# Preparing the first one-hots of a pair's selected tiles one chunk earlier in a two-layer graph kernel

**Profiler page.** One profiled execution on the slowest core, in us unless ns is written; L12 is line 12 of the kernel. 1 busy time (PEld: TensorE's weight loads), 2 busy tenths in 40 slices (PEclk: granted clock), 3 DMA queues, 4 the chain that ended last, 5 costly groups with the idle time before them and its releaser, 6 DMA issues. The chain is left out here.

```text
span 2613.8 us, 47710 instructions
## 1 busy us (share of the span) xinstructions
PE 2119.0 (81%) x13270; PEld 1646.8 (63%) x13271; DVE 1527.0 (58%) x3250; ACT 692.1 (26%) x1175; POOL 1543.9 (59%) x1693
## 2 busy tenths in 40 slices
PE   4766676767676668588898988989889899999997
PEld 3766676766676667345555555555555444999996
DVE  5433344334433446676666666666666788677776
ACT  3211111111111114421111111111111576344444
POOL 6777777777777772777766766666675000950002
PEclk9989888888888889578898989989899899999998
DMA  4222222222222223644433334333343785244442
GB/s 108 73 65 71 71 63 73 71 63 71 72 64 71 63 59 93 201 150 140 134 121 121 123 133 134 120 120 123 126 141 115 260 306 190 98 147 147 154 146 82
DMA packets 133157, 306.23 MB, mean 117 GB/s; under 512 B 34875, under 2 KB 83812, under 8 KB 115296
## 3 DMA queue, kind: packets, MB, share of 16 engines
q1 hardware_dynamic: 77040, 155.43, 18.2%
q0 software_dynamic: 47936, 98.17, 14.4%
q10 hardware_dynamic: 8112, 51.91, 5.0%
HBM read 241.95 MB, written 63.42 MB: 117 GB/s over the span
## 5 line engine op out<-in xcount | busy, mean ns | idle before, releaser
L770 POOL DMA_INDIRECT G<-in_x,srcT x782 | 746.0, 954 | 246.2 <-issue 180.1
L785 POOL DMA_INDIRECT G<-btab,srcT x716 | 675.5, 943 | 347.5 <-issue 197.6
L869 PE MATMUL PS<-BIG,G 128*128 128x192 f32 x1564 | 355.2, 380 | 268.4 <-PEq L36 268.4
L992 PE MATMUL PS<-BIG,ACC 128*128 128x384 bf16 x2112 | 412.2, 356 | 104.6 <-PEq L36 104.6
L869 PEld LDWEIGHTS PS<-BIG,G 128*128 128x128 f32 x1564 | 297.7, 220 | 300.3 <-issue 299.6
L992 PEld LDWEIGHTS PS<-BIG,ACC 128*128 128x128 bf16 x2112 | 212.5, 104 | 259.9 <-issue 155.8
L1146 ACT ACTIVATE BIG<-PS 128x768 f32<-128x768 f32 x196 | 158.5, 809 | 787.0 <-ACTq L36 787.0
L1461 DVE TENSOR_TENSOR ACC<-ACC,PS 128x24 f32 x782 | 140.5, 180 | 330.8 <-DVEq L36 239.9
L880 PE MATMUL PS<-BIG 128*128 128x192 f32 (+1 forms) x1584 | 324.2, 366 | 0.5 <-PEq L36 0.5
L1672 DVE TENSOR_SCALAR BIG<-typ_i 128x1920 bf16<-128x1920 bf16 x220 | 250.3, 1146 | 118.4 <-DVEq L36 117.6
L880 PEld LDWEIGHTS PS<-BIG 128*128 128x128 f32 x1584 | 313.6, 224 | 0.6 <-issue 0.6
(11 more groups left out here) (204 smaller groups left out, 2228.6 us busy)
## 6 DMA issues: line engine op xcount, KB each, us to landing
BIG<-spill SPq DMA_DIRECT2D x90, 1024.0 KB, 4.8
spill<-BIG ACTq DMA_DIRECT2D x49, 1024.0 KB
BIG<-rel_d SPq DMA_DIRECT2D x49, 322.5 KB
G<-in_x,srcT POOLq DMA_INDIRECT x782, 2.5
typ_i<-in_edge_type SPq DMA_DIRECT2D x97, 128.0 KB
BIG<-atab SPq DMA_DIRECT2D x196, 60.0 KB
G<-btab,srcT POOLq DMA_INDIRECT x716
atab<-BIG SPq DMA_DIRECT2D x12, 384.0 KB, 3.0
```

The source lines that it names most:

```text
L770: nc.gpsimd.indirect_dma_start(out=G[0:n, g % 2, t, :], out_offset=None, in_=x, in_offset=bass.IndirectOffsetOnAxis(ap=srcT[0:n, TPG * g + ...
L785: nc.gpsimd.indirect_dma_start(out=G[0:n, g % 2, t, :], out_offset=None, in_=btab[:, :], in_offset=bass.IndirectOffsetOnAxis(ap=srcT[0:n, ...
L869: mm = pe.matmul(PS[:, 2 * c + q // 2, (q % 2) * ZW:(q % 2 + 1) * ZW], G[:, h, TPC * k + q, :], soh[:, p, TPC * c + q, :, :].rearrange("p ...
L992: mm = pe.matmul(picked, table_part(w, a), pick_oh[:, BATCH * (b % 2) + w % BATCH, :], start=(w == 0 and a == 0), stop=False, skip_group_c ...
```

**Timings so far.**

- median time: 2615.2 us
- profiled execution, its own time and its span: 2615.57 us, 2613.8 us
- busy share of TensorE / VectorE / ScalarE / GpSimd: 81% / 58% / 26% / 59%
- of TensorE in 1400 to 1600 us of the span: 175.50 us of 200
- VectorE, ScalarE and GpSimd there: 131.07, 35.11 and 133.99 us
- mean granted clock of TensorE there: 0.91

**Reference program.**

```python
def _L1_gnn_ref(h, src, dst, theta_w, phi_w, fc1_w, bn0_g, bn0_b, bn1_g, bn1_b):
    x_src = h[src]
    x_dst = h[dst]
    e = (x_dst - x_src) @ theta_w.T + x_src @ phi_w.T
    e = jax.nn.relu(_bn(e, bn0_g, bn0_b))
    e = e @ fc1_w.T
    e = jax.nn.relu(_bn(e, bn1_g, bn1_b))
    agg = jax.ops.segment_sum(e, dst, num_segments=n)
    cnt = jax.ops.segment_sum(jnp.ones((e.shape[0],), e.dtype), dst, num_segments=n)
    x = agg / jnp.maximum(cnt, 1.0)[:, None]
    return jax.nn.relu(x + h)

x = _layernorm(x + _L0_gnn_ref(x, src, dst, edge_type_32, edge_weight1, ...), axis=-1)
x = _layernorm(x + _L1_gnn_ref(x, src, dst, ...), axis=-1)
```

**Modification.** The selection of pair i+1 is started at the end of pair i. The digits are loaded one group earlier (with the second group of the pair before), TensorE spreads them just ahead of the matmuls of the last batch of pair i (in its seventh chunk), and ScalarE writes the codes ahead of its copy of pair i's last chunk. VectorE compares batches 0 and 1 in the last chunk of pair i, and the later batches in other chunks than before; the comparisons stand behind that chunk's own one-hots, as before, and ahead of its moments. TensorE sums the batches in the same chunks as before. The loops of SyncE and TensorE leave one more pair out at their end.

```diff
--- before.py
+++ after.py
@@ -448,12 +448,23 @@
 
             return picking(g, h, use) and h == 1 and k == CPG - 1
 
-        def picked_batches(g, h, use, k):
+        def prepares(g, h, use):
+
+            return h == 1 and not (isinstance(use, int) and not FIRST_PICK <= use + 1 < ODD)
+
+        def summed_batches(g, h, use, k):
 
             if not picking(g, h, use):
                 return ()
-            at_c = CPG * h + k
-            return {0: (0,), 1: (1, 2), 2: (3,), 3: (4, 5), 4: (6,), 5: (7, 8), 6: (9,)}.get(at_c, ())
+            return {0: (0,), 1: (1, 2), 2: (3,), 3: (4, 5), 4: (6,), 5: (7, 8), 6: (9,)}.get(CPG * h + k, ())
+
+        def compared_batches(g, h, use, k):
+
+            if prepares(g, h, use) and k == CPG - 1:
+                return 0, 1
+            if not picking(g, h, use):
+                return ()
+            return {1: (2,), 2: (3, 4), 3: (5,), 4: (6, 7), 5: (8,), 6: (9,)}.get(CPG * h + k, ())
 
         def swept_tiles(g, h, use, k):
             return range(PICK_Q) if picks(g, h, use, k) else real_tiles(g, k)
@@ -689,8 +700,8 @@
 
             def load_windows(wide_chunks):
                 def one(g, h, use):
-                    if picking(g, h, use) and h == 0:
-                        load_pick(use)
+                    if prepares(g, h, use):
+                        load_pick(use + 1)
                     for k in range(CPG):
                         if k == CPG // 2 and not last(g, NG):
                             load_digits(g + 1, 1 - h)
@@ -709,9 +720,9 @@
                         u = unit_of(g, k)
                         if u is not None and u >= 2:
                             load_unit(u)
-                        if isinstance(g, int) and (g, k) == (2 * FIRST_PICK - 1, 0):
+                        if isinstance(g, int) and (g, k) == (2 * FIRST_PICK - 2, 1):
                             store_picks()
-                by_pairs(sp, NG, one, head=FIRST_PICK)
+                by_pairs(sp, NG, one, head=FIRST_PICK, tail=1)
             sp.wait_ge(widest_c_known, 1)
             by_width(sp, widest_chunk(sp), load_windows)
 
@@ -983,10 +994,12 @@
                 pe.matmul(pick_spread, onesb[0:2, :], pick_rows[0:2, :], start=True, stop=True,
                           skip_group_check=True).then_inc(pick_spread_done, 1)
 
-            def pick_rows_of(b):
+            def sum_picks(b, spread):
                 if b == 0:
                     take(pe, pick_copied)
                 take(pe, pick_oh_ready)
+                if spread:
+                    spread_picks()
                 for w in range(BATCH * b, min(BATCH * (b + 1), NW)):
                     for a in range(3):
                         mm = pe.matmul(picked, table_part(w, a), pick_oh[:, BATCH * (b % 2) + w % BATCH, :],
@@ -1004,8 +1017,6 @@
                     for k in range(CPG):
                         if wide_chunks:
                             reach = reach_of(pe, CPG * g + k)
-                        if picking(g, h, use) and h == 0 and k == 0:
-                            spread_picks()
                         reached(pe, "pe", b_gathered[CPG * h + k], b_landed(g, h, use, k))
                         take(pe, e_free)
                         for q in (range(PICK_Q) if picks(g, h, use, k) else range(TPC)):
@@ -1038,9 +1049,10 @@
                             further_windows(pe, reach, further)
                         if isinstance(g, int) and (g, k) == (2 * FIRST_PICK - 1, CPG - 1):
                             pe.wait_ge(tab_ready, NBU)
-                        for b in picked_batches(g, h, use, k):
-                            pick_rows_of(b)
-                by_pairs(pe, NG, one, head=FIRST_PICK)
+                            spread_picks()
+                        for b in summed_batches(g, h, use, k):
+                            sum_picks(b, b == NBATCH - 1 and prepares(g, h, use))
+                by_pairs(pe, NG, one, head=FIRST_PICK, tail=1)
             pe.wait_ge(widest_c_known, 1)
             by_width(pe, widest_chunk(pe), edge_features)
 
@@ -1221,7 +1233,7 @@
                     u = unit_of(g, k)
                     if u is not None:
                         unit_high_part(u)
-                    if picking(g, h, use) and h == 0 and k == 0:
+                    if prepares(g, h, use) and k == CPG - 1 and not (isinstance(use, int) and use < FIRST_PICK):
                         code_picks()
                     take(act, look_done)
                     act.sem_inc(g_free, 1)
@@ -1240,6 +1252,8 @@
                     act.sem_inc(e_copied, 1)
                     if u is not None:
                         unit_mid_part(u)
+                    if prepares(g, h, use) and k == CPG - 1 and isinstance(use, int) and use < FIRST_PICK:
+                        code_picks()
                 act.sem_inc(dig_free, 1)
                 act.dma_start(spill[bass.ds(g, 1), :, :].rearrange("o p n -> (o p) n"), stage[:, stage_of(g, h), :]).then_inc(stored[h], 16)
             by_pairs(act, NG, store_e, head=FIRST_PICK, tail=HELD // 2)
@@ -1684,8 +1698,6 @@
                         u = unit_of(g, k)
                         if isinstance(g, int) and (g, k) == (1, 1):
                             split_picks()
-                        for b in picked_batches(g, h, use, k):
-                            pick_hots(b)
                         if wide_chunks:
                             reach = reach_of(dve, CPG * g + k)
                             take(dve, look_first)
@@ -1700,6 +1712,8 @@
                             dve.sem_inc(look_done, 1)
                         if u is not None:
                             unit_rest_part(u)
+                        for b in compared_batches(g, h, use, k):
+                            pick_hots(b)
                         if k >= 1:
                             first_moments(g, h, use, k - 1)
                         if u is not None:
```

**Predicted.** TensorE sets the pace before, GpSimd's gathers after: 22 pairs give 103 us, the last group takes 9 us back, so 2615.2 - 94 = 2521 us, range 2510 to 2548 us.

**After the run.** Change in run time: -4.1%.

The kernel takes 2509.1 us (median of 4 runs, 2508.12 to 2511.29) against 2615.4 us before: ratio 0.9593, 95% interval 0.9576 to 0.9609, or 106 us less.

The account below looks back on a forecast made before the run.

Parts of the forecast that it names:

- The main cause of the gain: Ahead of each pair's first batch: starting its chain early cuts TensorE's 4.90 us wait to 0.5 us.
- The low clock: TensorE's first batch after the wait: 15 matmuls take 4.96 us at the lower clock level, 2.4 us lost a pair.
- What was left of TensorE's pair: TensorE's pair after the change: 33.6 us plus waits of 0.5 and about 1.2 us, 35.4 us in all.
- GpSimd as the new limit: GpSimd's gathers take over: 29 a pair at 1.25 us, 36.2 us; a pair falls by 4.7 us, 22 pairs by 103 us.
- 9 us given back at the end: Last group: its 14 gathers, no longer done early, show as 17.5 us against about 8 us of work.
- The forecast's way to a slower kernel: TensorE's long wait breaks into four or more, 11 us lost a pair against 7.3; about 2700 us; slower: 0.04.

**Why the prediction had the way of the gain right and its size wrong.**

The forecast said: TensorE waits 4.9 us in each pair for the first one-hots and then runs its first batch at half the clock; the change takes most of both away; then GpSimd's gathers, 1.25 us each, become the limit and a pair falls to 36.2 us; the last group gives 9 us back; 2521 us, range 2510 to 2548 us. Measured were 2509.1 us, a gain of 106 us instead of 94. The wait, the clock and the new limit were as forecast. What was not: the new limit did not hold from the first of these pairs on, because GpSimd came to it with a lead.

**The main cause of the gain: shown.** The preparation of a pair's first one-hots (spread, codes, comparison: 6.57 us from spread to first batch before) stood in front of TensorE; started at the end of the preceding pair, it takes 5.24 us and runs beside 4.5 us of TensorE's other work. The wait ahead of the first batch fell from 4.90 to 0.75 us and the batch itself from 4.96 to 2.60 us, and a pair from 40.96 to 35.23 us. With this part of the change kept, and two later batches compared as late as before, the kernel took 2511.6 us and its pairs 35.24 us.

**The low clock was a cost of its own: shown, its size right.** The forecast put it at 2.4 us a pair. In the kernel before the granted clock was 0.63 at the end of the wait and 0.50 (1.2 GHz) in the batch behind it. With 18 unused matmuls in the same wait it stayed at 1.00 (2.4 GHz), the batch took 2.60 us and the kernel took 2565.6 us: 49 us less without any shorter chain. The Trainium skill, "TensorE: Matmul & The Clock Gate", section "What's actually happening", calls the throttled state the default that activity releases; by that rule unused work in the wait should keep the clock up, and this case's 0.50 against 1.00 agrees.

**What was left of TensorE's pair: near, by two errors that cancel.** Forecast were 33.6 us without waits, 0.5 us of wait ahead of the first batch and 1.2 us in the next chunk, 35.4 us in all; measured were 0.75 us, 0.40 us ahead of that chunk's lookup, and 35.23 us. The two waits were 1.15 us, not 1.7 us, and with 33.6 us would make 34.8 us. But a wait costs more than the idle time that its row shows: after it the first batch starts 1.01 us behind the start of the matmuls ahead of it, where a later batch in the same pair starts 0.11 us behind. By such start times the two waits cost about 1.7 us.

**GpSimd as the new limit: shown.** After the change its 716 gathers follow one another every 1.248 us from 1037.5 to 1930.1 us. With 49 matmuls (about 8 us) fewer in each pair the kernel took 2513.5 us, no less: the first two pairs fell to 29.6 and 31.0 us, and then TensorE waited up to 4.6 us for rows and the pairs took 36.25 us in the mean. The Trainium skill, "Perfetto Trace Analysis", section "What "DMA-bound" means", names the issuing engine's track, solid with DMA slices, as one of the places where a kernel can be bound, apart from the 16 DMA engines; the trace agrees, with gaps of 0.3 us on GpSimd at a DMA share of 0.45.

**The step that failed: every one of the 22 pairs priced at GpSimd's 36.2 us, and 9 us given back at the end.** The forecast reckoned as if GpSimd had no lead when the first such pair begins. It had one: its first gather of this stage starts at 1037.5 us, long before that pair, which begins at 1133.0 us. In between there is time for (1133.0 - 1037.5) / 1.248 = 76 gathers, and the pairs ahead need only 64: a lead of 12 gathers. Pairs of 35.23 us spend it at about 1 us each, so for 13 of the 22 pairs TensorE's own time counted; only at 1601.3 us did it first wait for gathered rows (0.89 us, then 2.73 us in the next pair). When the last group begins, at 1920.4 us, (1920.4 - 1037.5) / 1.248 = 707 gathers are under way and 702 have been used, so 5 of the 12 are still ahead. The 7 that were spent are 8.7 us, and by that much the 22 pairs (787.4 us) are shorter than 22 x 36.2 = 796 us. So all pairs together gave 112 us, not 103. The 5 that were left belong to the last group, for which the forecast counted all 14 gathers as still to come: it took 15.1 us, not 17.5, against 9.8 us before, not 8, so 5.3 us came back, not 9. Those two terms, 9 and 4 us, are the 12 us by which the forecast was off, to rounding.

Holding the first gather back by 24 us, and nothing else, made the kernel 29 us slower (2538.6 us). There the lead at the first pair was 3 gathers, (1145.6 - 1061.6) / 1.248 = 67 against 64, and the mean pair 36.20 us: this confirms that the lead was what the forecast missed. The last 5 us of those 29 are not explained by the shift.

**What would have hit it.** The stage is an unbroken row of 716 gathers after the change, since TensorE's own pair is shorter than 29 of them. So the last one starts at 1038.0 + 715 x 1.248 = 1930.3 us, and the stage ends about 5 us later, for landing and the last chunk (the kernel after shows 1930.1 and 1935.4 us; the 5 us could not be read ahead of the run). The kernel before ended this stage at 2041.8 us. That is 106 us, 2509 us in all, from a start that could be read in the trace of the kernel before.

**The forecast's way to a slower kernel did not come.** It was that the long wait breaks into many short ones, each followed by the low clock. The short waits of 0.75 and 0.40 us left the granted clock at 1.00 over 1200 to 1600 us. Only single waits of about 3 us for gathered rows were, in some pairs, followed by the low level (1.2 GHz) for a while. In the kernel after, 3.04 us of wait was followed by 30 matmuls in 6.16 us instead of 5.04 (mean granted clock 0.76 over those 7 us), but 2.73 us of wait by 30 matmuls in 5.04 us at 1.00; with the gathers started later, 2.77 us was followed by 6.86 us. The longest wait of that kind, 5.97 us in the last group, left its last chunks at 0.50.

**What to carry to other kernels.**

When a change hands the limit to another engine, count that engine's work from its own first instruction of the stage, not per round from the moment the change acts: a lead is spent before the new limit is felt. A wait of TensorE of several microseconds is priced with what the engine loses at the lower clock behind it, here half as much again. And once the new limit is reached, further cuts on the old one bring nothing: 49 matmuls fewer in each pair shortened two pairs, until the lead was spent, and not the kernel.

**What the runs showed of the hardware that was not expected.**

Where TensorE's own pair was only 1 us shorter than 29 gathers, it did not wait a little more in every pair. With the gathers started later most pairs ran at TensorE's own 35.24 us, and one in several took 39 to 41 us, with a single wait of about 3 us for rows, followed by the lower clock (granted clock 0.97 over 200 us with two such pairs, 1.00 in a stretch of 200 us without). In that pair GpSimd gains the lead that the next pairs spend, and the mean is again that of 29 gathers, 36.20 us. With 49 matmuls fewer, and so about 8 us between the two, TensorE waited in every pair from the third on.

Filling a wait with unused matmuls, 4.26 us of them in each pair, was worth 1.9% of the kernel, although the one-hots for which TensorE waited came no sooner.
